# A bias row scaled by node degree: made for each row tile, or made once and loaded in pairs

**Trace summary.** How to read it: one execution, slowest core, us unless ns; L and a number is a source line. 1 busy time by engine, 2 the same in 40 slices (tenths; PEclk the granted TensorE clock), 3 DMA queues, 4 the chain that set the end, 5 groups by cost and what they waited for, 6 DMA issues and landing times.

```text
span 1359.7 us, 33921 instructions
## 1 busy us (share of the span) xinstructions
PE 1257.3 (92%) x11846; PEld 857.4 (63%) x11846; DVE 1176.4 (87%) x2825; ACT 1126.0 (83%) x2171; POOL 865.2 (64%) x1212
## 2 busy tenths in 40 slices
PE   3689998999999998999989999899999999899987
PEld 2456755677557775577656776567755776566654
DVE  6699899898998889988899888988899888888873
ACT  4598888988898888988879888988879888798863
POOL 5656667765686666766667666766658656664562
PEclk9799999999999999999999999999999999999998
DMA  8596655666566755666566665666656676653331
GB/s 254 151 174 145 156 130 130 137 149 153 126 136 133 160 148 120 142 125 164 125 133 132 149 156 124 139 144 148 145 125 131 131 169 131 129 117 75 75 71 47
DMA packets 467081, 184.53 MB, mean 136 GB/s; under 512 B 361568, under 2 KB 456160, under 8 KB 466912
## 3 DMA queue, kind: packets, MB, share of 16 engines
q1 hardware_dynamic: 466336, 181.31, 59.5%
q10 hardware_dynamic: 576, 1.05, 0.4%
HBM read 64.82 MB, written 33.55 MB: 72 GB/s over the span
## 4 chain that ended last, share of the span: by engine, by line
PE 66%; DVE 10%; issue 9%; ACT 6%; DMA 4%; POOL 3%; SPq 1%; DVEq 0%; POOLq 0%; ACTq 0%
PE t_ps L738 18%; PE s_ps L727 12%; PE o_ps L760 10%; PE side_ps L890 8%; PE side_ps L810 4%; PE side_ps L869 4%; PE side_ps L841 3%; DVE probs L1156 3%; PE o_ps L766 2%; ACT probs L951 2%; DVE probs L1174 2%; DMA h_t<-h 2%; PE side_ps L856 2%; DVE probs_t L1165 1%; ACT probs_t L959 1%
## 5 line engine op out<-in xcount | busy, mean ns | idle before, releaser
L1156 DVE CUSTOM_DVE_ANT_0 probs<-s_ps,mask_add 128x1024 f32<-128x1024 f32 x504 | 614.9, 1220 | 117.2 <-PE s_ps L727 112.9
L951 ACT ACTIVATE probs<-probs,neg_max 128x1024 f32<-128x1024 f32 x504 | 581.0, 1153 | 110.0 <-DVE neg_max L1156 107.0
L1348 POOL TENSOR_TENSOR probs<-probs 128x256 f16<-128x256 f32 x504 | 348.8, 692 | 383.4 <-DVE probs L1174 383.4
L738 PE MATMUL t_ps<-ident,probs 128*128 128x128 f32 x3024 | 425.9, 275 | 43.5 <-ACT probs_t L959 28.1
L738 PEld LDWEIGHTS t_ps<-ident,probs 128*128 128x128 f32 x3024 | 352.3, 141 | 180.1 <-issue 71.7
L959 ACT COPY probs_t<-t_ps 128x512 f32<-128x512 f32 x512 | 295.7, 578 | 48.4 <-PE t_ps L738 40.7
L727 PE MATMUL s_ps<-k_op,q_op 128*128 128x512 f16 x1024 | 308.0, 383 | 6.7 <-DMA k_op<-qk_next 6.7
L1165 DVE COPY probs_t<-t_ps 128x256 f32<-128x256 f32 x512 | 211.0, 412 | 1.5 <-PE t_ps L738 1.4
L760 PE MATMUL o_ps<-probs_t,v_op 128*32 128x256 f32 x3072 | 206.9, 387 | 4.9 <-DVE o L1187 4.9
L1174 DVE CAST probs<-probs 128x256 f16<-128x256 f32 x504 | 175.4, 348 | 1.2 <-ACT probs L951 1.2
L727 PEld LDWEIGHTS s_ps<-k_op,q_op 128*128 128x128 f16 x1024 | 87.2, 98 | 93.6 <-DVE neg_max L1156 40.3
(11 more groups left out here) (96 smaller groups left out, 1379.3 us busy)
## 6 DMA issues: line engine op xcount, KB each, us to landing
x_in<-in_x SPq DMA_DIRECT2D x62, 256.0 KB, 3.0
probs_t<-probs SPq DMA_TRANSPOSE x512, 2.4
qk_other<-qk SPq DMA_DIRECT2D x32, 256.0 KB, 2.6
out<-base SPq DMA_DIRECT2D x32, 256.0 KB, 2.4
v_next<-m SPq DMA_DIRECT2D x24, 256.0 KB, 2.5
v_op<-v_next SPq DMA_DIRECT2D x16, 384.0 KB, 3.6
qk_next<-qk SPq DMA_DIRECT2D x24, 256.0 KB, 2.5
q_op<-qk_next SPq DMA_DIRECT2D x20, 256.0 KB, 4.1
```

What stands on the lines that cost most here:

```text
L738: mm = pe.transpose(t_ps[:, half, P * j:P * j + P], probs_of(u)[:, P * k:P * k + P], ident32[:, :])
L951: nc.scalar.activation(at, at, ACT.Exp, bias=neg_max[:, u:u + 1], scale=-1.0, accum_out=row_sum[:, u:u + 1]).then_inc(r.sems["exp"], 1)
L1156: nc.vector.tensor_tensor_reduce(out=probs_of(u), in0=s_ps[:, u % 2, :], in1=mask_add[:, 2 * qb + qt, :], scale=-1.0, scalar=3e38, op0=ALU ...
L1348: nc.gpsimd.tensor_tensor(probs16[:, u % 4, 1, :], probs_of(u)[:, KT * P:N], probs16[:, u % 4, 0, :], ALU.subtract).then_inc(r.sems["plo"], 1)
```

**Timings so far.**

| what | value |
|---|---|
| median of 3 runs | 1362.36 us (1359.62 to 1365.11) |
| the profiled execution's own time | 1361.55 us |
| its span in the profile | 1359.7 us |
| TensorE busy | 1257.3 us, 92% |
| VectorE busy | 1176.4 us, 87% |
| ScalarE busy | 1126.0 us, 83% |
| GpSimd busy | 865.2 us, 64% |
| DMA: mean busy share of the main queue | 59.5% of 16 engines |
| granted TensorE clock, mean | 0.986 of full speed |

**Computes.**

```python
h = relu(layernorm(x))
x = x + attention(h, adj)              # 8 heads of 32, masked where adj == 0
h = relu(layernorm(x))
mi, mj = h @ Wi.T, h @ Wj.T
deg = adj.sum(axis=1)
x = x + deg[None, :, None] * (mi + b) + adj @ mj
```

**Change tried.** The eight products `b * deg` are made once, in units 9 to 23 of the first batch, and each is stored to a DRAM tensor. For each tail SyncE loads two of them at once, right after that tail's turn of h, into `own_bias`, which is now twice as wide. GpSimd adds both tiles in one instruction at the unit after the norm's. The row `b` itself sits in the second half of `own_bias` until the first load.

```diff
+OWN_BIAS = tuple(range(9, 25, 2))
...
+    own_dram = nc.dram_tensor("own_bias_all", (P, NT, D), F32, kind="Internal").ap()
...
-        bias_msg = sb("bias_msg", [P, D], F32)
-        own_bias = sb("own_bias", [P, D], F32)
+        own_bias = sb("own_bias", [P, 2, D], F32)
+        bias_msg = own_bias[:, 1, :]
...
-        def add_own_bias(eng, r, order, tile):
-            i = r.plan.messages(tile)
-            eng.wait_ge(*r.count("ownbias", i))
+        def add_own_bias(eng, r, order, m):
+            i = r.plan.tails.index(m) + 1
+            eng.wait_ge(*r.count("ownload", 16 * i))
             eng.wait_ge(*r.count("relu", order + 1))
-            eng.tensor_tensor(base[:, tile, :], base[:, tile, :], own_bias[:, :], ALU.add).then_inc(r.sems["self"], 1)
+            eng.tensor_tensor(x1_of(m), x1_of(m), own_bias[:, :, :], ALU.add).then_inc(r.sems["self"], 1)
...
-            eng.wait_ge(*r.count("self", i))
+            eng.wait_ge(*r.count("self", (i + 1) // 2))
...
+            def keep_own_bias(tile):
+                sp.wait_ge(s_ownmade, tile + 1)
+                sp.dma_start(own_dram[:, tile, :], own_bias[:, 0, :]).then_inc(s_ownkept, 16)
+
+            def load_own_bias(r, m):
+                sp.wait_ge(s_ownkept, 16 * NT)
+                if r.known("self", r.plan.tails.index(m)):
+                    sp.wait_ge(*r.count("self", r.plan.tails.index(m)))
+                at = 2 * m % NT
+                sp.dma_start(own_bias[:, :, :], own_dram[:, at:at + 2, :]).then_inc(r.sems["ownload"], 16)
...
-                    for order, _ in r.plan.norms_at(s, -1):
+                    for order, job in r.plan.norms_at(s, -1):
                         turn_h(r, order)
+                        if job[0] == "tail":
+                            load_own_bias(r, job[1])
...
+                    if r is ROUNDS[0] and s - 1 in OWN_BIAS:
+                        keep_own_bias(OWN_BIAS.index(s - 1))
...
-            def spread_own_bias(r, tile):
-
-                i = r.plan.messages(tile)
-                if i > 1:
-                    act.wait_ge(*r.count("self", i - 1))
-                elif r.known("self", 0):
-                    act.wait_ge(*r.count("self", 0))
-                nc.scalar.activation(own_bias[:, :], bias_msg[:, :], ACT.Copy, scale=deg[:, tile:tile + 1]
-                                     ).then_inc(r.sems["ownbias"], 1)
+            def spread_own_bias(tile):
+
+                act.wait_ge(s_const, 16 * 3)
+                if tile:
+                    act.wait_ge(s_ownkept, 16 * tile)
+                nc.scalar.activation(own_bias[:, 0, :], bias_msg, ACT.Copy, scale=deg[:, tile:tile + 1]
+                                     ).then_inc(s_ownmade, 1)
...
-                for t in range(2):
-                    for order, job in r.plan.norms_at(s, t):
-                        if job[0] == "tail":
-                            spread_own_bias(r, 2 * job[1] + t)
+                if r is ROUNDS[0] and s in OWN_BIAS:
+                    spread_own_bias(OWN_BIAS.index(s))
...
-                for t in range(2):
-                    for order, job in r.plan.norms_at(s, t):
-                        if job[0] == "tail":
-                            add_own_bias(pool, r, order, 2 * job[1] + t)
+                for order, job in r.plan.norms_at(s, 1):
+                    if job[0] == "tail":
+                        add_own_bias(pool, r, order, job[1])
```

More of the change, by code:

```diff
@@ L215, in totals @@
         out |= {n: tails for n in ("xbias", "x1done")}
-        out |= {n: 2 * tails for n in ("m32", "msghi", "msglo", "ownbias", "self", "base")}
+        out |= {n: 2 * tails for n in ("m32", "msghi", "msglo", "base")}
+        out |= {"ownload": 16 * tails, "self": tails}
         if self.prev:
@@ L341, in gnn_kernel @@
         s_const = sem("s_const")
+        s_ownmade = sem("s_ownmade")
+        s_ownkept = sem("s_ownkept")
         s_biasqk = sem("s_biasqk")
@@ L404, in gnn_kernel @@
             "msglo",
-            "ownbias",
+            "ownload",
             "self",
```

**Effect.** Change in run time: +0.42%.

The kernel became slower: 1367.14 us median (1362.71 to 1370.91, 20 runs) against 1360.73 us (1359.1 to 1365.11, 20 runs) for the kernel before. The ratio is 1.0042 with a 95% interval of 1.0031 to 1.0054, so about 5.7 us were lost (the two medians lie 6.4 us apart). The profiled execution took 1369.8 us, which is above the median of its kernel.

A forecast was written before the change was run, and what follows sets the result against it. The prediction took the chain to pass from engine to engine, TensorE giving 66% of the span, with the change counting only where ScalarE ends last. It summed 1362.4 - 4 = 1358 us, range 1349 to 1367 us.

The forecast's parts named there:

- the eight stores: In the first batch: 8 stores are added, whose spreads now wait for the store before; no time was given.
- two units as about 5 us: In the later loads: each is wanted two units, about 5 us, after issue, against about 3.0 us to landing.
- the 32 loads behind the turns of h: In the queue: 32 loads of 256 KB follow the turns, so should not lengthen the exposed 3.22 us.
- Its strongest rival: At the turns of h: exposed 3.22 us grows 1.5 us in seven batches, near 1369 us; over 0.5% slower had 0.14.
- two thirds of 0.8 us in each of seven batches, 4 us: On the chain where ScalarE ends last: two spreads, 0.41 and 0.40 us; 5.7 us over seven batches, 4 us counted.
- the pair's add: On GpSimd: two adds of 740 ns become one of about 1.2 us, 8 us less over the run; nothing counted.

**Why the prediction was wrong.**

**The main cause.** The forecast was 4 us faster, 1358 us; the kernel took 1367.14 us. It lost 0.42% because the eight products are made and stored in units 9 to 23 of the first batch, one DMA store each, through one buffer. The making and storing alone, added to the kernel before, cost 0.42% (1368.52 us). With the eight stores replaced by one of 1 MB in unit 30, and no spread waiting for a store, the changed kernel took 1361.55 us, 0.9986 of before, and its first batch was 0.4 us late instead of 6.7 us.

**How the stores cost it.** There are two ways. First, ScalarE, which works in program order, stood still 7.9 us in all for a store that had to land before the next product could be made. Taking this wait away alone brought 1363.81 us (1.0012 of before). Second, what was left then: SyncE's queue was already issuing for 21.6 of 24 us in the kernel before; six store issues of 2.7 us together put off the first turn of h behind them, and TensorE then waited 2.4 us for that turn. In the changed kernel itself TensorE was late already and did not wait for it. Stores of a sixteenth of the bytes, which no spread waits for, left the same delay (4.3 against 4.4 us), so this second part goes by the issues and not by the bytes.

**The step that failed.** The prediction named the eight stores, "whose spreads now wait for the store before", but gave them no price, so they stood in the sum as nothing; they measured 6.6 us by the start of the second batch. For its loads it took two units as about 5 us, and two units is also what lies between two spreads. That is the mean of a whole batch (159.7 us for 64 units). In the kernel before, units 8 to 24 of the first batch take 1.98 us on average (31.7 us for 16); no tails of an earlier batch stand beside them. In the changed kernel a store landed 2.2 to 4.7 us after its issue, and it was issued up to 1.9 us after its spread had ended. The Trainium skill's page "DMA: Bandwidth & Descriptors", section "Anatomy of one DMA — SWDGE (gpsimd) path", puts the fixed cost of a DMA at about 2.0 us, mostly for confirming the landing; that fit is for another issue path than SyncE's. The shortest landing of a 128 KB store here, 2.2 us, is near it; that of an 8 KB store, 1.6 us, is below it. So three things were missing: the wait behind the issue, the length of a unit in this batch, and the load on the queue.

**The loads: right.** The prediction expected the 32 loads behind the turns of h to cost nothing. Its strongest rival was that they hold up those turns by 1.5 us in each of seven batches, to end near 1369 us. With 31 of the 32 loads left out the kernel took 1367.88 us, no less than with them. GpSimd waits for loads, 15.9 us in all, but elsewhere it idles 403.3 us for VectorE. That the rival's time came close to the measured one was luck: its mechanism was not at work.

**The saving: there, but the clock took most of it back.** The prediction counted two thirds of 0.8 us in each of seven batches, 4 us. Among the second to the seventh batch, those in which the clock stays full last 159.7 to 159.8 us in the kernel before (four of them). In four kernels with the change (as it stands, without the wait for the stores, with one late store, and with 8 KB stores put back) such batches last 159.2, 159.5, 159.9, 159.4, 159.5 and 159.2 us, a mean of 159.45. That is 0.3 us a batch, 2 us over seven, from few batches. Whole runs at like clock give more. Those with a mean granted clock of 0.984 to 0.987 took 1356.0 to 1358.1 us with one late store (4 runs) and 1360.4 to 1365.3 us in the kernel before (16 runs). This compares runs, none of which held the clock fixed. By these two estimates the saving is some 2 to 5 us, about what was forecast. But little of it reaches the median. With the batches at half clock counted in, the six batches last 160.1 us on average in the kernel before, and 160.1 to 160.6 us in the kernels with the change. Even with one late store the time is 0.9986 of before, with an interval of 0.997 to 1.0003. There is also a new link: the pair's add, which the prediction left out because GpSimd mostly idles, now stands in the chain right behind the subtraction of the same width. Chain of waits of the kernel after, in the sixth batch:

```profile
870.90 1.17 POOL h L441
872.07 1.28 POOL base L475
```

GpSimd's share of the chain rose from 3% to 6%. What this link costs was not tried by itself.

**What the clock took.** The forecast held no term for the granted clock. In five of those six batches of the changed kernel's trace the granted clock fell to half, the 1.2 GHz level, for a short stretch 15 to 25 us into the batch; in the kernel before it did so in two of the six. Such a batch lasts about 1 us longer: 160.7 and 161.0 us before, 160.2 to 160.7 us after (one took 162.7 us). Windows of 6 us in the sixth batch after (busy us of TensorE, weight loads, VectorE, ScalarE and GpSimd with counts in brackets; granted clock, DMA share, GB/s), with the drop in both:

```profile
854.00:860.00 6.00, 3.66 (x22) 2.27 (x24) 5.96 (x14) 4.15 (x8) 2.23 (x4) 0.81 0.51 133
860.00:866.00 6.00, 5.88 (x64) 3.30 (x57) 4.81 (x15) 4.68 (x9) 3.11 (x4) 0.90 0.70 144
```

And the window that answers to the first of them in the sixth batch before, without a drop:

```profile
846.00:852.00 6.00, 3.66 (x36) 2.00 (x36) 5.71 (x15) 4.08 (x9) 2.28 (x5) 1.00 0.50 131
```

TensorE was busy 3.66 us of the six in the first window and in this one, with the drop and without it. In every such batch of every trace it stands idle twice there, 1.2 us from 12.2 us and 1.1 us from 14.3 us into the batch, so its own work at that place does not tell which batch has the drop.

These three drops more are the likely reason why the delay in the changed kernel's trace grew from 6.6 to 9.8 us up to the eighth batch instead of shrinking, together with one turn of h in the seventh batch that landed after 4.6 us, for which TensorE waited 2.1 us; the kernel before has such a turn, with a wait of 2.2 us, in the eighth.

The drops go with the change of the tails. The five kernels with the pair's add have one in 24 of 30 such batches (with 31 loads left out, in all six); one of the 24 came at 25 us, behind TensorE's wait for the late turn. The two that keep the spreads, the kernel before and that one with the making added, have one in 4 of 12. The median over the runs of the mean granted clock is 0.981 to 0.983 in the five and 0.985 in the two. Why the changed tails bring more drops stays open. By these traces it is nearly three drops a run, an estimate of about 3 us. With 4 us saved, 6.6 us lost to the stores and 3 us to the clock, the sum comes near the measured loss of 5.7 us.

**What to carry to other kernels.**

Work moved into a first batch "once" still has to fit the engine that waits and the queue that issues there. Price it in the very units where it is put, with the length that a unit has there, not with the mean of the kernel. A store whose buffer is wanted again costs its issue, its place in the queue and its landing, so give such products a place each and store them together where the queue has room. Count issues, not only bytes: here a queue that issued for 21.6 of 24 us put the next turn off by 2.6 us for 2.7 us of added issues, though no row of busy shares shows it. And compare the granted clock beside the time when a change is worth a few microseconds: here it took back most of the saving.

**What the runs showed of the hardware that was not expected.**

Eight stores of 8 KB delayed the batch as much as eight of 128 KB: they issue in 0.35 to 0.58 us alike (one small store took 1.52 us), and by unit 30 the first batch was 4.3 and 4.4 us late. A turn of the probabilities by DMA occupies SyncE's queue for 1.2 us and more, twice a plain load (0.58 us), so that 64 turns a batch fill about half of it before anything else is issued (64 times 1.2 us is 77 us of 160). At the same two idle gaps of TensorE, 1.2 and 1.1 us, the granted clock fell in some batches and not in others: in 23 of 30 with the changed tails, in 4 of 12 with the old ones.
